# Reordering the hand-over from strip attention to cross attention in a one-core decoder layer

**Trace summary.** How to read it: one execution, slowest core, us unless ns; L and a number is a source line. 1 busy time by engine, 2 the same in 40 slices (tenths; PEclk the granted TensorE clock), 3 DMA queues, 4 the chain that set the end, 5 groups by cost and what they waited for, 6 DMA issues and landing times.

```text
span 159.5 us, 3173 instructions
## 1 busy us (share of the span) xinstructions
PE 136.8 (86%) x1045; PEld 82.8 (52%) x1047; DVE 125.0 (78%) x325; ACT 91.5 (57%) x251; POOL 49.3 (31%) x96
## 2 busy tenths in 40 slices
PE   7799587876398779999999988689999999599992
PEld 2344365333365233444444444344668789489981
DVE  4578775499168899999999966746578998999994
ACT  3026855372562248988899759559545476256530
POOL 8433230114001311220222223113333554365640
PEclk9999999997559999999999999999999999999999
DMA  5999101866007061440000000000000000001001
GB/s 141 376 345 329 47 0 25 176 114 88 0 7 128 0 109 30 70 60 15 6 4 8 6 0 4 6 0 0 0 4 0 0 0 2 0 6 33 0 0 33
DMA packets 8415, 8.67 MB, mean 54 GB/s; under 512 B 840, under 2 KB 6480, under 8 KB 8400
## 3 DMA queue, kind: packets, MB, share of 16 engines
q1 hardware_dynamic: 7968, 7.46, 20.3%
q10 hardware_dynamic: 432, 1.02, 1.9%
HBM read 4.94 MB, written 0.26 MB: 33 GB/s over the span
## 4 chain that ended last, share of the span: by engine, by line
PE 42%; DVE 35%; ACT 10%; issue 7%; DMA 3%; POOL 1%; POOLq 1%; DVEq 0%; ACTq 0%
PE ps L1095 9%; PE ps L1081 6%; DVE big L772 5%; PE ps L1064 5%; DVE xbo L783 5%; ACT big L419 5%; DVE big L753 4%; PE ps L1110 3%; DVE m L791 3%; DMA xs<-x 3%; DVE big L756 2%; PE ps L1113 2%; PE ps L951 2%; PE ps L970 2%; DVE xn L567 2%
## 5 line engine op out<-in xcount | busy, mean ns | idle before, releaser
L791 DVE TENSOR_REDUCE m<-ps 128x2 f32<-128x1024 f32 x32 | 38.6, 1217 | 2.0 <-PE ps L1064 1.3
L484 ACT ACTIVATE pT<-ps 128x512 f32<-128x512 f32 x64 | 34.5, 590 | 4.3 <-PE ps L1081 3.9
L323 POOL TENSOR_TENSOR big<-big 128x256 f32<-128x256 f32 x32 | 25.2, 787 | 31.9 <-DVE big L756 31.9
L508 ACT ACTIVATE big<-ps,bup 128x256 f32<-128x256 f32 x32 | 15.0, 469 | 12.5 <-PE ps L1113 12.5
L1110 PE MATMUL ps<-xnT,wexp 128*128 128x256 f32 x64 | 20.2, 397 | 1.9 <-DVE big L753 1.8
L1095 PE MATMUL ps<-pT,vaug 128*32 128x256 f32 x256 | 20.5, 391 | 0.0
L1081 PE MATMUL ps<-qst,kst 64*128 64x256 bf16 x128 | 20.0, 274 | 0.4 <-ACT pT L484 0.2
L753 DVE TENSOR_SCALAR big<-ps,w 128x256 f32<-128x256 f32 x32 | 15.2, 476 | 5.7 <-PE ps L1110 5.4
L512 ACT ACTIVATE big<-big 128x256 f32<-128x256 f32 x32 | 13.2, 414 | 10.4 <-DVE big L753 10.0
L1113 PE MATMUL ps<-xnT,wexp 128*128 128x256 f32 x64 | 19.1, 380 | 0.0
L1064 PE MATMUL ps<-kst,qst 64*128 64x512 bf16 x64 | 17.3, 396 | 2.0 <-ACT big L419 2.0
(11 more groups left out here) (132 smaller groups left out, 192.2 us busy)
## 6 DMA issues: line engine op xcount, KB each, us to landing
wexp<-gu SPq DMA_DIRECT2D x1, 2048.0 KB, 12.1
kst<-kparts SPq DMA_DIRECT2D x16, 128.0 KB, 3.2
qst<-qparts SPq DMA_DIRECT2D x16, 64.0 KB, 2.4
ctx_sb<-ctxT ACTq DMA_DIRECT2D x1, 512.0 KB, 5.3
w<-pack ACTq DMA_DIRECT2D x1, 284.0 KB, 6.2
xs<-x SPq DMA_DIRECT2D x1, 256.0 KB, 4.1
wv<-packv SPq DMA_DIRECT2D x1, 256.0 KB, 5.8
out<-xbo SPq DMA_DIRECT2D x4, 64.0 KB, 1.6
```

Source lines behind the costliest of these rows:

```text
L323: nc.gpsimd.tensor_tensor(gu3[:, n % 2, :], g1[:, n % 2, :], u3[:, n % 2, :], ALU.mult).then_inc(gu3_ready, 1)
L484: nc.scalar.activation(pT2[:, g % RING, s::2, :], psb(4 + s).rearrange("p (j q) -> p j q", j=2), ACT.Exp, scale=float(HD2) ** -0.5).then_i ...
L791: nc.vector.tensor_reduce(m2[:, qt, 2 * pair:2 * pair + 2], ps[:, s2_bank(g):s2_bank(g) + 2, :], AX.X, ALU.max).then_inc(m2_ready, 1)
```

**Timings so far.**

- time, median of 3 (lowest, highest): 161.17 us (161.02, 161.21)
- profiled execution: its time, its span: 161.25 us, 159.5 us
- TensorE busy (PE): 136.8 us, 86%
- VectorE busy (DVE): 125.0 us, 78%
- ScalarE busy (ACT): 91.5 us, 57%
- GpSimd busy (POOL): 49.3 us, 31%

**Computes.**

```python
# self-attention: 8 heads of 16, 2 key heads, window 32, a sink in the softmax
scores = einsum('bhqd,bhkd->bhqk', q, k) / sqrt(16); scores = where((j <= i) & (j > i - 32), scores, -65504)
m = maximum(scores.max(-1), sink_bias); e = exp(scores - m)
x = x + (e / (e.sum(-1) + exp(sink_bias - m))) @ v @ Wo.T + bo
# cross-attention: 16 heads of 8, 512 keys
x = x + softmax(q2 @ k2.T / sqrt(8)) @ v2 @ Wo2.T          # q2 from layernorm(x), k2 and v2 from ctx
# experts: top 2 of 8
x = x + sum(top2_weight * (down(act(gate, up)) + down_bias))  # from layernorm(x)
```

**Modification.** Batch 1's key projection goes ahead of its query projection, into bank 1 and not 6, and its copy ahead of tile 1's on ScalarE; the four expansions of those keys on VectorE (`spread_keys`) are split two and two around `turn1(1)`. Tile 2's masks and scores go ahead of the context values, the norm and the queries of cross-attention, with its maxima between them. On ScalarE tile 3's first exponentials go ahead of the copy of tile 2's transposes, its second half ahead of tile 2's spread sums. Tile 2's output and `turn1(2)` move into step 1, its projection and residual into step 2, behind the row scores and the row maximum of the step; tile 3's denominators and spill move behind the row maximum of step 1. Eight idle products are gone, five ahead of the transposes become six ahead of `row_scores(0)`. The reciprocals of the sums are taken on 8 columns and then copied out to 128, where the reciprocal itself wrote 128.

```diff
-        XNT_BANK, K_BANK, V_BANK = (6, 5), (4, 6), 6
+        XNT_BANK, K_BANK, V_BANK = (6, 5), (4, 1), 6
...
 # ScalarE
             softmax1(1, 1)
+            keys1(1)
             pT1_half(1)
             spread_sums(1)
-            keys1(1)
...
             softmax1(2, 0)
             softmax1(2, 1)
+            softmax1(3, 0)
             pT1_half(2)
-            softmax1(3, 0)
+            softmax1(3, 1)
             spread_sums(2)
-            softmax1(3, 1)
             high_parts(1)
...
 # VectorE
-                nc.vector.reciprocal(rden1[:, t, :, :], den1[:, t, :].unsqueeze(2).to_broadcast([P, H1, HD1])).then_inc(rden1_ready, 1)
+                link(nc.vector.reciprocal(rden1[:, t, :], den1[:, t, :]))
+                nc.vector.tensor_copy(rwide[:, t, :, :], rden1[:, t, :].unsqueeze(2).to_broadcast([P, H1, HD1])).then_inc(rwide_ready, 1)
...
             turn_spill(1)
+            spread_keys(1, (0, 1))
             turn1(1)
+            spread_keys(1, (2, 3))
             residual1(1)
             dve.wait_ge(m7_read, use["y1", 1] + 1)
             moments(1, x1, tiles_of(0))
-            spread_keys(1)
+            maxima1(2, 0)
             normalise(1, x1, tiles_of(0), 3)
+            maxima1(2, 1)
             single("q2", 0)
-            maxima1(2, 0)
-            maxima1(2, 1)
             context_keys(1)
...
             pT1_half(2)
-            turn1(2)
-            denominators(3)
-            turn_spill(3)
             for g in range(LAST + 1):
...
-                if g == 1:
-                    residual1(2)
+                if g == TILE2_OUT:
+                    denominators(3)
+                    turn_spill(3)
+                    turn1(2)
                 if g == TILE3_TURN:
                     pT1_half(3)
+                    residual1(2)
...
 # TensorE
             strip_projection(0)
+            keys1(1)
             queries1(1)
             values1(1)
             strip_transposes(1)
-            keys1(1)
             strip_sums(1)
             strip_output(1)
             strip_projection(1)
+            strip_masks(2)
+            strip_scores(2)
             context_values(0)
-            pe.wait_ge(m7_read, use["xn2", 0])
-            idle_products(8, M7)
             single("xn2", 0)
-            strip_masks(2)
             single("q2", 0)
-            strip_scores(2)
             context_keys(1)
...
             pe.wait_ge(m7_read, use["q2", 0] + 1)
+            idle_products(6, M7)
             row_scores(0)
-            idle_products(5, M7)
             strip_transposes(2)
             strip_sums(2)
-            strip_output(2)
             for g in range(LAST + 1):
...
                     row_scores(g)
-                if g == 1:
-                    strip_projection(2)
+                if g == TILE2_OUT:
+                    strip_output(2)
...
                 if g == TILE3_TURN:
                     strip_transposes(3)
+                    strip_projection(2)
```

More of the change, by code:

```diff
@@ L111, in build @@
         den1 = sb("den1", [P, NT, H1])
-        rden1 = sb("rden1", [P, NT, H1, HD1])
+        rden1 = sb("rden1", [P, NT, H1])
+        rwide = sb("rwide", [P, NT, H1, HD1])
         pT1 = sb("pT1", [P, 2, H1, P])
@@ L192, in build @@
         kT_ready, kexp_ready, vpad_ready = sem("kT_ready"), sem("kexp_ready"), sem("vpad_ready")
-        s1_ps, negm1_ready, p1_ready, esink_ready, rden1_ready = (sem("s1_ps"), sem("negm1_ready"), sem("p1_ready"), sem("esink_ready"), sem("rden1_ready"))
+        s1_ps, negm1_ready, p1_ready, esink_ready, rwide_ready = (sem("s1_ps"), sem("negm1_ready"), sem("p1_ready"), sem("esink_ready"), sem("rwide_ready"))
         rspread_ps, rspread_ready = sem("rspread_ps"), sem("rspread_ready")
@@ L212, in build @@
         turned_at = lambda g: (g - LAG2 - LAGV - 4) // 4 if g >= LAG2 + LAGV + 4 and (g - LAG2 - LAGV) % 4 == 0 else None
-        TILE3_TURN, TILE3_OUT = 2, 3
+        TILE2_OUT, TILE3_TURN, TILE3_OUT = 1, 2, 3
         BACKGROUND = {6: ("xn2", 1), 7: ("q2", 1), 27: ("o2T", 0), 28: ("y2", 0), 31: ("xn3", 0), 32: ("router", 0), 35: ("cwT", 0), 36: ("bias", 0)}
@@ L384, in keys1 @@
             def keys1(b):
-                act.wait_ge(kv1_ps, (1, 4)[b])
+                act.wait_ge(kv1_ps, (1, 3)[b])
                 nc.scalar.activation(kT[:, b * S:(b + 1) * S], ps[:, K_BANK[b], 0:S], ACT.Identity, bias=wcol("bk")).then_inc(kT_ready, 1)
@@ L584, in queries1, with spread_keys @@
                 nc.vector.tensor_scalar(qT[:, cols], ps[:, M7, 0:S], wcol("bq"), float(HD1) ** -0.5, ALU.add, ALU.mult).then_inc(m7_read, 1)
-            def spread_keys(b):
+            def spread_keys(b, heads):
                 cols = slice(b * S, (b + 1) * S)
                 dve.wait_ge(kT_ready, b + 1)
-                for h in range(NHALF):
+                for h in heads:
                     nc.vector.tensor_scalar(kexp[:, h, cols], kT[:, cols], w1[:, c1["head"][0] + h:c1["head"][0] + h + 1], None, ALU.mult).then_inc(kexp_ready, 1)
@@ L597, in spread_values @@
             def spread_values(b):
-                dve.wait_ge(kv1_ps, 2 + b)
+                dve.wait_ge(kv1_ps, 2 + 2 * b)
                 nc.vector.tensor_tensor(by_pair(vspill[:, b, :, :]), rows(ps[0:WIN, V_BANK, 2 * P:3 * P]), rows(vcol("bv")[0:WIN]), ALU.add).then_inc(vpad_ready, 1)
@@ L708, in _ @@
             queries1(0)
-            spread_keys(0)
+            spread_keys(0, range(NHALF))
             dve.wait_ge(vzeroed, 2)
@@ L862, in keys1 @@
                 else:
-                    pe.wait_ge(vpad_ready, 6)
+                    pe.wait_ge(pT1b_ready, 1)
                 mm(ps[:, K_BANK[b], 0:S], wcol("wk"), xnT[:, 0, cols(b)], start=True, stop=True).then_inc(kv1_ps, 1)
@@ L891, in context_values @@
                 if c == 0:
-                    pe.wait_ge(kT_ready, 2)
+                    pe.wait_ge(vpad_ready, 6)
                 else:
@@ L954, in strip_sums @@
             def strip_sums(t):
-                pe.wait_ge(rden1_ready, t + 1)
+                pe.wait_ge(rwide_ready, t + 1)
                 pe.wait_ge(pT1a_ready, t + 1)
-                mm(ps[:, turn_bank(t, 0), 0:P], rden1[:, t, :, :].rearrange("p h d -> p (h d)"), identf, start=True, stop=True).then_inc(rspread_ps, 1)
+                mm(ps[:, turn_bank(t, 0), 0:P], rwide[:, t, :, :].rearrange("p h d -> p (h d)"), identf, start=True, stop=True).then_inc(rspread_ps, 1)
             def strip_output(t):
```

**Estimate beforehand.** Before TensorE fills up, about 22 to 52 us, VectorE's row maxima wait for strip tiles 2 and 3. Gain 7.4 - 1.2 - 0.8 = 5.4 us, so 161.2 - 5.4 = 155.8 us, between 153.8 and 158.4.

**After the run.** Run time went down by 3.6%.

| | before | after |
|---|---|---|
| median of 4 runs each (lowest, highest) | 161.09 us (160.24, 161.21) | 154.82 us (154.73, 156.15) |
| span of the profiled execution | 159.5 us | 152.9 us |

The ratio is 0.9642, with a 95% interval of 0.959 to 0.9695: 6.3 us faster. VectorE's busy time hardly moves (123.7 us where it was 125.0), so its waiting went; TensorE's falls by 3.6 us (133.2 where it was 136.8), with fewer idle products and a clock that no longer falls.

The account below looks back on a forecast made before the run.

Parts of the forecast that it names:

- 0.8 us for a slow TensorE clock: TensorE, granted clock 0.50 in this stretch before: its queue now decides more often, so 0.8 us is taken off the gain.
- Tile 2's first exponential at 32.3 us: Strip attention to cross-attention: tile 2's scores come ahead of cross queries; second row maximum near 39.5 against 46.88, 7.4 us earlier.
- Given back: 1.2 us of VectorE work: VectorE: tile 3's denominators and spill and tile 2's turn now stand behind the second row maximum, about 1.2 us lost.
- The reciprocals, perhaps 0.5 us in sum: VectorE: a 0.95 us reciprocal becomes a short one and a copy, perhaps 0.5 us in sum, inside the other times.
- The expansion of keys moves into idle gaps: The expansion of keys (1.14 us) moves into idle gaps, already inside the other times.
- What arrives earlier ends earlier: From 60 us TensorE is busy nearly throughout, so the 5.4 us gained earlier reaches the end: 161.2 to 155.8 us.
- The rival: With seven fillers fewer TensorE stays at 1.2 GHz after 51 us, doubling some 6.5 us of products: 162.6 us; slower 0.04.

**Why the prediction was right, and where its terms were off.**

The prediction was 155.8 us, between 153.8 and 158.4; measured were 154.82 us, a ratio of 0.9642 (0.959 to 0.9695). The direction, the place and most of the terms held; the gain was 6.3 us where 5.4 were forecast. One term, 0.8 us for a slow TensorE clock, was wrong.

**The main cause** is that the chain from strip attention to the row maxima of cross-attention has lost several waits, so that the second row maximum starts at 39.09 us instead of 46.88. The largest that the runs price in the old kernel was a circle between two engines. In the kernel before, tile 3's exponentials stood on ScalarE behind the copy of tile 2's first transposes, and tile 2's last transposes, the copy and the second row scores stood behind those exponentials, whose first four ended at 41.81 us. In the kernel after they run straight behind tile 2's and end at about 36.9. With ScalarE's order alone put into the old kernel the third row maximum came 2.9 us earlier and the time fell by 2.5 us (ratio 0.9844, 0.978 to 0.9908; by the medians of all executions by 2.0), but a part of that is TensorE's clock, low from 38.1 to 48.4 us in the trace of the kernel before and only from 38.6 to 42.0 in this one. With the order alone taken out of the new kernel the span grew by 1.3 us (154.2 against 152.9). So the circle is a large part, but not most of the 6.3 us; the other parts priced are the clock (1.4 us), shorter reciprocals (1.15) and tile 2's early scores (0.7).

**Point by point.**

- *Tile 2's first exponential at 32.3 us, the four of tile 3 ending near 37.0, the second row scores near 38.7, the second row maximum near 39.5, 7.4 us earlier than before.* The trace has 31.92, 36.9, 38.66 and 39.09: 7.79 us earlier. The step held and was 0.4 us too small. Of it the early scores of tile 2 carry little: with them alone put back (and the eight idle products that stood ahead of them) the time at full clock was 155.38 and 155.68 us against 154.73 to 154.89, some 0.7 us.
- *Given back: 1.2 us of VectorE work (tile 3's denominators and spill, tile 2's turn) moved behind that maximum.* The fourth row maximum is 6.64 us earlier than it was, so 1.15 us were given back. The subtraction was right, but it only cancels a part of the 7.79 us and is no cost of the new order: with this work alone put back in its old place the kernel took 154.75 us at full clock, the same as with the change, since VectorE does the work either way.
- *0.8 us taken off for a TensorE at half clock.* This step failed. The forecast carried the clock of 0.50 between 38.5 and 46.9 us over into the new kernel, whose trace had 1.00 in the same stretch. Nothing was to be taken off, and something came on top. The old kernel with thirteen more idle products in TensorE's waits held the clock in that stretch, and its third row maximum started at 46.79 us instead of 48.19, so the low clock had cost 1.4 us there.
- *The reciprocals, perhaps 0.5 us in sum, inside the other terms.* The mechanism was right and the size was off. With the long reciprocals alone put back, the path grew by 0.29 us at tile 0, 0.43 at tile 1 and 0.43 between the second and the fourth row maximum, 1.15 us together. 0.95 us became 0.20 + 0.23 us each time. The one execution of that kernel near full clock was 2.1 us slower, so the size is not settled.
- *The expansion of keys moves into idle gaps.* It did, to 23.65 and 25.11 us, and tile 1's residual still follows its turn by 0.87 us. Though the old chain ran over the expansions for 1.04 us, that is worth little: with tile 2's scores put back late, and the expansions out of that place, the norm had to wait for GpSimd and started only 0.1 us sooner behind the residual.
- *What arrives earlier ends earlier.* The fourth row maximum moved by 6.64 us and the end by 6.6 us. Held.
- *The rival, a clock that falls sooner and stays low into the steps after 51 us, at 162.6 us.* It did not happen. (Its own terms, 155.8 and 6.5 us, add up to 162.3.) But the clock is not safe: one of four executions of the kernel after had a mean of 0.989 and took 156.15 us, 1.4 more than the others.

**What each part is worth.** Undone one by one in the new kernel the parts cost 1.3 us (ScalarE's order), 1.15 (reciprocals), 0.7 (early scores) and 0 to 0.3 (the output's place), with nothing for the fillers at full clock: some 3.3 of 6.3 us. Put into the old kernel ScalarE's order is worth more, and the clock comes in with it. At full clock the old kernel with that order took 157.50 and 157.60 us, 3.5 less than the 161.1 of the kernel before, of which no execution at full clock is on record. 1.4 us of these can be put down to the clock, by the third row maximum of the kernel with more idle products, which leaves an estimate of 2.1 us for the order. From 157.55 to the 154.8 of the kernel after it is 2.8 us, of which moving the fillers has 0.0 to 0.5, the reciprocals 1.15 and the early scores 0.7. The rest, 0.4 to 0.9 us, with the output's place in it, is not assigned. These are estimates from one trace or a few executions each. That the order is worth 2.1 us in the old kernel and 1.3 in the new one would fit that the early scores and the moved fillers already give the transposes a head start there; this is argued, not shown.

**The clock.** It fell in every execution of the kernel before whose clock is on record, and in one of four of the kernel after. With five fillers alone moved back behind the first row scores, TensorE waited 2.02 us with nothing to do, and the clock was low from 35.1 to 38.5 us. That kernel had a fallen clock in three of four executions, but so had the one with only tile 2's output put back, whose fillers stand ahead of the row scores; which part of the change keeps the clock up is not shown. The Trainium skill, "TensorE: Matmul & The Clock Gate", Part 1 ("What's actually happening"), says that the gate has two levels, 1.2 and 2.4 GHz, and that it watches the engine on a grid of its own that does not start with the kernel, so the same kernel can be caught differently from run to run. The runs here agree: mean clocks of 0.947 to 0.989 for the kernel before, and 0.989 to 1.0 for the kernel after.

**What to carry to other kernels.**

Before costing the waits of one engine, look for a circle between the orders of two: short copies done ahead of long work, where other work waits for both. Try a part alone in the old kernel and alone taken out of the new one, since its worth depends on what else was done: ScalarE's order was worth an estimated 2.1 us in the old kernel and 1.3 in the new one. And look at where the granted clock fell before a difference is put down to an order: here one fall cost 1.4 us or nothing, depending on its place, which is as much as most parts of the change brought, and two executions with the same mean clock need not have lost the same.

**What the runs showed of the hardware that was not expected.**

- VectorE's reciprocal took longer the more columns it wrote: 0.95 us for 128 columns and 0.20 us for 8, which works out to (0.95 - 0.20) / 120 = 6.3 ns a column, while the copy out to 128 columns takes 0.23 us. The Trainium skill, "VectorE: DVE Perf Modes", in its section on the 8-slice pipeline ("First, the fixed hardware budget"), says that the reciprocal is an iterative divide with a repeat count of 8 on the first two slices. The durations agree with an operation that is several times slower per element than a copy.
- The same kernel got very different clocks. Of 19 executions of the kernel before on one chip, seven had a mean clock of 0.968 and took 161.4 to 161.6 us, six had 0.978 and took 160.0 to 160.4, and three had 0.947 and took 162.9 to 163.5. It counts what a fall lands on. In the new kernel with only tile 2's output put back, one from 19.5 to 22.9 us put tile 2's first exponential 1.4 us later (33.28 against 31.92), while with only ScalarE's old order put back one from 40.1 to 43.5 us left the second, third and fourth row maximum 2.25 and 1.94 us apart, as they are without it (2.25 and 1.93).
- Thirteen idle products put into TensorE's waits in the old kernel made it 3 us slower (164.55 against 161.56 us), though TensorE still waited 0.60 and 0.68 us for ScalarE behind them. Its trace has a fall of the clock some 8 us behind the last of them, and three small DMA transfers after 60 us that took 2.9 to 3.0 us to land where their like took 1.7 to 1.9. The first may be chance, the second was not explained.
